# The experts' first bias moved into the last feature of the normalised rows, with stores, gathers and combines in another order

### What is the reference?

```python
x = x + A(layernorm(x), ctx);  x = x + B(layernorm(x));  x = x + C(layernorm(x), ctx);  x = x + D(layernorm(x))

def A(x, context, Wg, bg, W1, b1, W2, b2):          # E = 8, K = 2, FFN = 512
    scores, idx = top_k(context @ Wg + bg, 2)
    combine = sum(one_hot(idx, 8) * softmax(scores)[..., None], axis=-2)
    h = relu(einsum('bsd,edf->bsef', x, W1) + b1)
    y = einsum('bsef,efd->bsed', h, W2) + b2
    return einsum('bsed,bse->bsd', y, combine)

def B(x, Wg, W1, b1, W2, b2, W3, b3):               # E = 16 in 4 groups, 2 groups, top 4
    h = silu(x @ W1[e].T + b1[e]) * (x @ W3[e].T + b3[e])
    y = y + (h @ W2[e].T + b2[e]) * weight_of_expert[e]
```

### Which lines change?

The first 127 features of a normalised row are written as before and the last one is 1.0. As the features of a normalised row sum to zero, the last one is minus the sum of the others; so in the set-up the last row of each expert's W1 is subtracted from the other rows (`fold`, one f32 matmul with a matrix that is 1 on the diagonal and -1 in the last row), and b1 is loaded as the last row of the weights. ScalarE copies the result beside the staged weights and then rounds it as before. The bias matmul of `up_a`, its rows of `brows` and their way through DRAM are gone. The order of the context blocks, the stores of keys before the stores of rows, the places of the second combines of B and of its gathers among the gathers of slots change too.

```diff
@@ -48,7 +48,7 @@
...
 
-def build(nc, x, ctxT, first, early, c_kv, c_ones, a_w1, a_w2, b_w1, b_w3, b_w2, late, b_b2, c_w, d_fc1, d_fc2, d_scales, out):
+def build(nc, x, ctxT, first, early, c_kv, c_ones, a_w1, a_b1, a_w2, b_w1, b_w3, b_w2, late, b_b2, c_w, d_fc1, d_fc2, d_scales, out):
     with ExitStack() as ctx:
@@ -66,7 +66,7 @@
...
         ys_b = [nc.dram_tensor(f"b_rows{h}", (GB * BT, P), F32, kind="Internal").ap() for h in range(NH2)]
-        brow = nc.dram_tensor("bias_rows", (3, EA * FA + EA * P), BF16, kind="Internal").ap()
+        brow = nc.dram_tensor("bias_rows", (3, EA * P), BF16, kind="Internal").ap()
         brow2 = nc.dram_tensor("bias_rows2", (3, 2 * EB * P), BF16, kind="Internal").ap()
@@ -76,7 +76,7 @@
...
         region1 = sb("region1", [P, 4 * EA * FA], F32R)
-        with nc.sbuf_tensor("staged", [P, 16 * BT], F32) as staged:
+        with nc.sbuf_tensor("staged", [P, 24 * BT], F32) as staged:
             pass
@@ -178,7 +178,8 @@
...
         combT = xnt[0:EB, :]
-        BIASW = (AW + 2 * BW + EA * P) // P
+        BIASW = (2 * BW + EA * P) // P
+        less_last = sg[:, 0, 3 * P:4 * P]
         biasr, io128 = zb[:, 0, 0:BIASW], zb[:, 0, BIASW:BIASW + P]
@@ -203,6 +204,7 @@
...
         raw_hi, raw_lo = sem("raw_hi"), [sem(f"raw_lo{k}") for k in range(2)]
+        in_last, fold_mm, folded = sem("in_last"), sem("fold_mm"), sem("folded")
         bias_split, bias_out, bias_in = sem("bias_split"), sem("bias_out"), sem("bias_in")
@@ -277,10 +279,10 @@
...
         ESC = 2
-        KVB = (6, 7, 0, 1, 2, 3, 4, 5)
+        KVB = (4, 5, 0, 1, 2, 3, 6, 7)
         KAT, VAT = [4 * i + 9 for i in range(NB)], [4 * i + 11 for i in range(NB)]
         B2A, B2B = (0, 2, 4, 6), (1, 3, 5, 7)
-        CMB2 = (4, 7, 10, 13)
+        CMB2 = (6, 13, 18, 23)
         DST = (22, 23, 25, 26, 28, 29, 32)
@@ -339,6 +341,9 @@
...
 
+        def fold_buf(k):
+            return staged[:, (NRAW_A + k) * BT:(NRAW_A + k + 1) * BT]
+
         def raw_landed(k):
@@ -350,7 +355,7 @@
...
         def raw_view(k):
-            v, like = raw_buf(k)[:, 0:raw_src[k][0].shape[1]], raw_src[k][1]
+            v, like = (fold_buf(k) if k < EA else raw_buf(k))[:, 0:raw_src[k][0].shape[1]], raw_src[k][1]
             return v if len(like.shape) == 2 else v.rearrange("p (c d) -> p c d", c=like.shape[1])
@@ -392,12 +397,11 @@
...
                 load_raw(k)
+            sp.dma_start(staged[P - 1:P, NRAW_A * BT:], a_b1).then_inc(in_last, 16)
             sp.wait_ge(bias_split, 1)
-            sp.dma_start(brow[:, 0:AW].rearrange("k (p j) -> p k j", p=P), bias16[:, :, 0:AW // P]).then_inc(bias_out, 16)
-            c0 = AW // P
-            sp.dma_start(brow2.rearrange("k (p j) -> p k j", p=P), bias16[:, :, c0:c0 + 2 * BW // P]).then_inc(bias_out, 16)
-            c0 += 2 * BW // P
-            sp.dma_start(brow[:, AW:].rearrange("k (p j) -> p k j", p=P), bias16[:, :, c0:]).then_inc(bias_out, 16)
+            c0 = 2 * BW // P
+            sp.dma_start(brow2.rearrange("k (p j) -> p k j", p=P), bias16[:, :, 0:c0]).then_inc(bias_out, 16)
+            sp.dma_start(brow.rearrange("k (p j) -> p k j", p=P), bias16[:, :, c0:]).then_inc(bias_out, 16)
             for k in range(NRAW_A // 2, NRAW_A):
@@ -405,11 +409,10 @@
...
             sp.dma_start(b2b[:], b_b2).then_inc(in_late, 16)
-            sp.wait_ge(bias_out, 48)
+            sp.wait_ge(bias_out, 32)
             sp.wait_ge(cleared, 1)
-            sp.dma_start(brows[0:3, :], brow[:, 0:AW]).then_inc(bias_in, 16)
             sp.dma_start(brows[3:6, :], brow2).then_inc(bias_in, 16)
-            sp.dma_start(brows[6:9, 0:EA * P], brow[:, AW:]).then_inc(bias_in, 16)
+            sp.dma_start(brows[6:9, 0:EA * P], brow).then_inc(bias_in, 16)
             sp.wait_ge(x_got[0], 16 * NT)
@@ -431,7 +434,7 @@
...
                     sp.wait_ge(kv_mm, 2 * (i - 4) + 2)
-                u = (i + 2) % 4 * BT
+                u = i % 4 * BT
                 sp.dma_start(ctx2[:, u:u + BT], ctxT[:, b * BT:(b + 1) * BT]).then_inc(in_ctx[b % BH], 16)
@@ -497,10 +500,12 @@
...
                     load_slots(q + 2)
+                for i in range(NB):
+                    if 4 * q < VAT[i] + 2 <= 4 * q + 4:
+                        store_kv(i)
                 store_rows(q)
...
                     if 4 * q < VAT[i] + 2 <= 4 * q + 4:
-                        store_kv(i)
                         if i + 4 < NB:
@@ -572,6 +577,9 @@
...
                                  pattern=[[-1, P]], channel_multiplier=1))
+            step(g.affine_select(out=less_last, in_=ident[:], compare_op=ALU.not_equal, fill=-1.0, base=1 - P,
+                                 pattern=[[0, P]], channel_multiplier=1))
+            g.memset(wide[:, :, :, P - 1:P], 1.0)
             step(g.memset(lower[:], 1.0))
@@ -649,8 +657,8 @@
...
                     pool.wait_ge(a_sum, b - 1)
-                if b == 0:
-                    pool.wait_ge(kv_mm, 2 * NB)
+                if b < 2:
+                    pool.wait_ge(kv_mm, 2 * NB - 4 + 4 * b)
                 gather(ys_a, idx_a, b)
@@ -684,10 +692,10 @@
...
             gather_slots(4)
+            gather_slots(5)
             power(6, 7)
...
             scatter_a(4)
-            gather_slots(5)
             scatter_a(5, 0, 4)
@@ -727,13 +735,16 @@
...
             rows_b_landed(0)
+            gather_slots(QA + GB + 3)
             gather_b(0)
+            gather_slots(QA + GB + 4)
+            gather_slots(QA + GB + 5)
             gather_b(1)
-            gather_slots(QA + GB + 3)
+            gather_slots(QA + GB + 6)
             gather_b(2)
-            gather_slots(QA + GB + 4)
+            gather_slots(QA + GB + 7)
             gather_b(3)
-            for q in range(QA + GB + 5, QA + QB):
+            for q in range(QA + GB + 8, QA + QB):
                 gather_slots(q)
@@ -946,7 +957,7 @@
...
                     tt = (b % BH) * NT + t
-                    ins = v.tensor_scalar(dst[:, t * pitch:t * pitch + P], X[:, b * BT + t * P:b * BT + (t + 1) * P],
+                    ins = v.tensor_scalar(dst[:, t * pitch:t * pitch + P - 1], X[:, b * BT + t * P:b * BT + (t + 1) * P - 1],
                                           mvs[:, tt, 0:1], rstds[:, tt:tt + 1], ALU.subtract, ALU.mult)
@@ -1455,22 +1466,26 @@
...
 
-            def normal_rows(b, lo, hi):
+            def normal_rows(b, lo, hi, w):
                 i = b % BH
...
                     tt = i * NT + t
-                    ins = a.activation(wide[:, i, t, 0:P], X[:, b * BT + t * P:b * BT + (t + 1) * P], ACT.Identity,
+                    ins = a.activation(wide[:, i, t, 0:w], X[:, b * BT + t * P:b * BT + t * P + w], ACT.Identity,
                                        bias=nbias[:, tt:tt + 1], scale=rstds[:, tt:tt + 1])
...
             def table_a(b):
-                normal_rows(b, 0, NT).then_inc(row_a, 1)
+                normal_rows(b, 0, NT, P - 1).then_inc(row_a, 1)
                 eng.wait_ge(row_a, b + 1)
...
                 load_x(b)
-            for k in range(8):
+            eng.wait_ge(in_last, 16)
+            for k in range(EA):
+                eng.wait_ge(fold_mm, k + 1)
+                a.activation(fold_buf(k)[0:P - 1, :], hid_ps[k % 4][0:P - 1, :], ACT.Copy).then_inc(folded, 1)
+                eng.wait_ge(folded, k + 1)
                 split_high(k)
@@ -1522,9 +1537,9 @@
...
                             eng.wait_ge(scat, 128 * BH)
-                        normal_rows(b, 0, 2)
+                        normal_rows(b, 0, 2, P)
                     if T == APP[h][i] + 1:
-                        normal_rows(b, 2, NT).then_inc(r_xn, 1)
+                        normal_rows(b, 2, NT, P).then_inc(r_xn, 1)
                     if T == FWD[h][i]:
@@ -1763,7 +1778,15 @@
...
 
+            def fold(k):
+                eng.wait_ge(in_raw[raw_slot(k)], raw_landed(k))
+                if k >= 4:
+                    eng.wait_ge(folded, k - 3)
+                t.matmul(hid_ps[k % 4][:], less_last, raw_buf(k), start=True, stop=True).then_inc(fold_mm, 1)
+
             logits(0)
+            for k in range(EA):
+                fold(k)
             eng.wait_ge(chosen, 1)
@@ -1796,8 +1819,7 @@
...
                 e, z, js = ex_a[q][j], hid_ps[n % 2][:], slice(j * P, (j + 1) * P)
-                t.matmul(z, pick[:, 0, :], brows[:, bass.ds(e * FA, FA)], start=True, stop=False)
-                t.matmul(z, xTh[:, q % 2, js], w1h[:, bass.ds(e * FA, FA)], start=False, stop=False)
+                t.matmul(z, xTh[:, q % 2, js], w1h[:, bass.ds(e * FA, FA)], start=True, stop=False)
                 t.matmul(z, xTl[:, q % 2, js], w1h[:, bass.ds(e * FA, FA)], start=False, stop=False)
@@ -1859,7 +1881,7 @@
...
             eng.wait_ge(consts, 3)
-            eng.wait_ge(bias_in, 48)
+            eng.wait_ge(bias_in, 32)
             up_a(0)
@@ -1882,7 +1904,7 @@
...
                 for i in range(NB):
-                    b, u = KVB[i], (i + 2) % 4 * BT
+                    b, u = KVB[i], i % 4 * BT
```

(3 more changed lines are left out.)

### Where does the old version spend its time?

The page is one execution under the profiler, slowest core; times in us unless marked ns, Lnnn a source line. Parts: engine busy times, 40 slices in busy tenths (PEclk is TensorE's granted clock), DMA queues, the critical chain, the costliest instruction groups (busy, mean ns, idle before and its releaser), DMA issues.

```text
span 895.6 us, 18099 instructions
## 1 busy us (share of the span) xinstructions
PE 789.7 (88%) x5521; PEld 604.2 (67%) x5576; DVE 632.5 (71%) x1888; ACT 503.6 (56%) x976; POOL 395.8 (44%) x460
## 2 busy tenths in 40 slices
PE   3499889998988899998799899878999998998897
PEld 3478778787987687876688688645555555554675
DVE  6868544466569477779667566588888888885786
ACT  2545455565754557775366466534555555555786
POOL 6335774077000777500467740046766443445100
PEclk9999899998999899999899899989999999999899
DMA  9394377773112228202115220124455445441011
GB/s 308 117 332 135 124 237 198 232 223 110 51 49 80 68 66 334 74 22 77 42 56 146 69 61 13 58 76 123 127 148 141 130 112 161 111 118 48 12 36 48
DMA packets 96156, 104.60 MB, mean 117 GB/s; under 512 B 13401, under 2 KB 71145, under 8 KB 94780
## 3 DMA queue, kind: packets, MB, share of 16 engines
q1 hardware_dynamic: 79106, 80.77, 29.0%
q0 software_dynamic: 8608, 18.22, 8.1%
q10 hardware_dynamic: 8352, 4.46, 1.7%
HBM read 67.17 MB, written 36.23 MB: 115 GB/s over the span
## 4 chain that ended last, share of the span: by engine, by line
PE 53%; DVE 17%; POOL 10%; issue 7%; DMA 7%; ACT 3%; SPq 2%; DVEq 0%; POOLq 0%; ACTq 0%
PE y_ps L2038 4%; POOL yg L664 3%; PE y_ps L1951 3%; PE hid_ps L2014 3%; PE y_ps L1822 3%; PE hid_ps L1936 3%; PE hid_ps L2015 2%; PE hid_ps L2026 2%; PE tr_ps L2097 2%; DMA v_rows<-sg 2%; PE hid_ps L1919 2%; POOL yg L642 2%; PE tr_ps L2069 2%; PE hid_ps L1810 2%; POOL xr L634 1%
## 5 line engine op out<-in xcount | busy, mean ns | idle before, releaser
L634 POOL DMA_INDIRECT xr<-b_tokens,idx_sb x70 | 67.2, 960 | 122.1 <-DVE idx_sb L891 101.9
L1113 DVE TENSOR_TENSOR hl<-hid_ps,hh 128x512 fp32r<-128x512 f32 x78 | 53.8, 690 | 61.3 <-ACT hh L1503 60.7
L1280 DVE TENSOR_REDUCE negmax<-hid_ps 128x4 f32<-128x512 f32 x128 | 85.8, 683 | 12.0 <-PE hid_ps L2015 11.6
L1822 PE MATMUL y_ps<-region,hh 128*128 x312 | 86.1, 353 | 8.0 <-DVE hl L1113 7.8
L642 POOL DMA_INDIRECT yg<-a_rows,idx_a x64 | 61.6, 963 | 53.2 <-PE cb_ps L1899 34.1
L664 POOL DMA_INDIRECT yg<-b_rows,idx_b x64 | 61.8, 965 | 43.7 <-DMA b_rows<-yo 26.3
L1497 ACT ACTIVATE zb<-hid_ps 128x512 f32<-128x512 f32 x78 | 46.4, 595 | 57.5 <-PE hid_ps L1802 57.5
L1227 DVE TENSOR_TENSOR zb<-hid_ps,sg 128x256 f32<-128x256 f32 x70 | 29.7, 424 | 66.7 <-ACT sg L1590 41.2
L1584 ACT ACTIVATE sg<-hid_ps 128x512 f32<-128x512 f32 x70 | 41.7, 596 | 61.4 <-PE hid_ps L1921 61.3
L2015 PE MATMUL hid_ps<-region 128*128 128x512 f32 x128 | 75.6, 592 | 0.0
L1951 PE MATMUL y_ps<-region,hh 128*128 x280 | 74.7, 344 | 0.6 <-DVE hl L1238 0.6
(11 more groups left out here) (344 smaller groups left out, 2394.7 us busy)
## 6 DMA issues: line engine op xcount, KB each, us to landing
region<-k_strips SPq DMA_DIRECT2D x128, 64.0 KB
region<-k_strips SPq DMA_DIRECT2D x32, 256.0 KB, 2.9
region<-hl SPq DMA_DIRECT2D x128, 64.0 KB, 2.0
k_strips<-k_halves SPq DMA_DIRECT2D x24, 256.0 KB, 4.7
region<-nought SPq DMA_DIRECT2D x6, 1024.0 KB, 13.1
a_rows<-yo SPq DMA_DIRECT2D x20, 256.0 KB
b_rows<-yo SPq DMA_DIRECT2D x18, 256.0 KB
staged<-a_w_in SPq DMA_DIRECT2D x16, 256.0 KB, 6.8
```

The lines of the kernel that those rows point to most:

```text
L634: g.indirect_dma_start(xr[:, q % 3, j * RB:j * RB + w], None, src, bass.IndirectOffsetOnAxis(ap=rows.bitcast(U32), axis=0)).then_inc(x_got ...
L1280: v.tensor_reduce(negmax[:, s % 2, b, :], hid_ps[b % 2][:].rearrange("p (i k) -> p i k", i=HG), AX, ALU.max, negate=True).then_inc(c_max, 1)
L1822: t.matmul(y[:, c0:c0 + 2 * P], hh[:, n % 2, cs], w2a[:, bass.ds(e * (2 * FA) + c * 2 * P, 2 * P)], start=c == 0, stop=False)
```

### What were the times without the change?

| quantity | before |
| --- | --- |
| median of 3 runs | 892.51 us (890.3 to 893.62) |
| the profiled execution's own time | 897.39 us |
| its span in the profile | 895.6 us |
| TensorE matmul busy | 789.7 us (88%) |
| TensorE weight loads busy | 604.2 us (67%) |
| VectorE busy | 632.5 us (71%) |
| ScalarE busy | 503.6 us (56%) |
| GpSimd busy | 395.8 us (44%) |

### What was expected?

The prediction took TensorE, busy over 90% of the first experts' stage, as the limit there. It summed -15.5 - 5 + 3 = -17.5 us to 875 us, between 867 and 882.

### Did it help?

Run time went down by 1.5%.

| quantity | before | after |
| --- | --- | --- |
| median of 4 runs each | 891.92 us | 878.35 us (877.18 to 879.46) |
| ratio, 95% interval | | 0.9847 (0.9821 to 0.9874) |
| span of the profiled execution | 895.6 us | 875.4 us |
| matmul busy | 789.7 us | 785.0 us |
| waits of PE for the low half of the hidden rows, first experts | 7.8 us | 9.7 us |

The kernel became 13.6 us faster by the medians. The two profiled spans lie 20.2 us apart, as the profiled execution of the kernel before (897.39 us) was 5.5 us longer than its median and that of the changed kernel (877.18 us) 1.2 us shorter. So the traces show where time moves more surely than how much.

The account below looks back on a forecast made before the run.

Parts of the forecast that it names:

- The bias matmuls: First experts' stage: one bias matmul of 0.225 us less in each of 78 tiles, 17.5 us, of which 15.5 us counted.
- The orders of the first stage: First experts' stage: the reordered stores and the earlier first gather of rows were counted for nothing.
- The second experts' gathers: Second experts' stage: of 18 us that PE waits for gathered slots and a late split, 5 us expected back.
- The set-up: Set-up: the fold's eight matmuls and eight ScalarE copies make the tables end 1 to 4 us later; counted as +3 us.

### Why the time came out in the range and the reasons did not

The main cause of the gain is the order of stores and gathers, not the bias matmuls. With all the new orders alone, and all bias matmuls kept, the kernel took 880.46 us where before took 896.08 (ratio 0.9823, 0.9750 to 0.9896). With the constant feature and the fold alone it took 895.68 (0.9999, 0.9966 to 1.0032). The forecast of 875 us against a measured 878.35 rested on a large term that was nearly empty and on a term set to zero that held the gain. The two errors nearly cancelled, and that is luck.

**The bias matmuls: 15.5 us forecast, 4 us measured without the fold.** Two steps failed.

- The size of one. The forecast took 0.225 us from the distances of the modelled ends. The leanest tiles of the first experts have a period of 2.28 us with the matmul and 2.12 us without it, 0.16 us, so 78 of them make 12.5 us. Before, the next f32 weight load of 0.19 us ran beside the bias matmul (both began at 110.10 us); that part of it is exposed without the matmul is read from the rows and was not tried by itself. The Trainium skill, page TensorE: Matmul & The Clock Gate, section Step-by-step: what each phase is for, says that TensorE pulls weight loads ahead of matmuls in flight; the trace agrees, with the load and the bias matmul at the same 110.10 us.
- What a saved microsecond is worth. With the matmuls left out (and the bias missing from the result) and nothing else changed the kernel took 891.68 against 896.08 us (0.9954, 0.9921 to 0.9988). From 45.6 to 299.6 us, between the same tiles in both traces, TensorE was busy for 218.2 instead of 226.9 us and idle for 8.7 us more. From 45 to 300 us its wait for VectorE's split of the hidden rows (`hl`) grew from 7.8 to 11.2 us, its wait for the copy of the values from 4.8 to 8.4 us, and that for gathered slots from 4.2 to 5.1 us. The last two are dates set by a store and by GpSimd's queue, and in this trace they did not come earlier with a faster TensorE; why the first grew was not separated. The forecast had only the first wait in view and gave it 2 us. A part went with a lower clock: it was 0.97 instead of 1.00 from 138 to 200 us and 0.88 instead of 0.93 from 260 to 300 us, by estimate at most 4 us (0.03 x 62 + 0.05 x 40), some of it within the waits. With the new orders in place too, leaving the matmuls out moved the trace by 5.8 us and the time by 2 us by the ratios, with the wait for `hl` at 8.0 instead of 5.1 us; how much of the 12.5 us a kernel with no other wait would get was not settled.

**The orders of the first stage: "count for nothing" in the forecast, as much as the whole gain in the runs.** This step was wrong. VectorE copies each block's values into one buffer, `sg`, and must wait until the previous block's store has read it. The queue engine issued that store behind the store of the slot rows, which itself waits until a whole group of tiles is done: rows at 126.40 us, values at 127.78. VectorE stood until 132.59 us, and behind its copy stood the split that TensorE needed. With this order alone changed, the kernel took 887.39 against 895.0 us (0.9915, 0.9888 to 0.9942). With the gather of the sixth group of slots also put ahead of eight scatters, it took 882.31 (0.9875, 0.9844 to 0.9905); that gather had cost TensorE a wait of 4.2 us that ended at 101.75 us, and from 100 to 106 us its granted clock was 0.50. Behind the idle 2 us at 131.4 us four microseconds ran at a granted clock of 0.57. From 96 to 138 us the clock was 0.88 before and 1.00 after, with 212 and 300 matmul records. The forecast gave each of these orders nothing without asking who waits behind the store and behind the scatters. The Trainium skill, page TensorE: Matmul & The Clock Gate, section Architectural detail: the array is 16× 32×32, not 1× 128×128, says that VectorE's queue is strictly first in, first out; the trace agrees, as the split started at 133.20 us, only behind the copy of 132.59 us.

**The second experts' gathers: 5 us forecast, none measured.** From the first tile of the second experts to their tile 60 the changed kernel gained 0.1 us on the one before (-17.3 and -17.4 us). Before, VectorE stood 4.6 us at the second combine (to 507.79 us) and TensorE 3.5 us behind it. After, that wait is gone and a new one stands a little later:

```profile
509.12 1.66 POOL L758 TENSOR_TENSOR rstd<-veps,mhalf 128x8 f32<-128x8 f32 x1
```

```profile
510.82 1.11 DVE L808 TENSOR_SCALAR xnt<-X,mv,rstd 128x128 f32<-128x128 f32 x4 [6.36 <-POOL rstd L758]
```

```profile
513.52 0.87 PE L1958 MATMUL hid_ps<-ident,zb 128*128 128x128 f32 x3 [4.39 <-DVE hl L1249]
```

The power that attention's first normalisation needs is GpSimd's last piece behind its gathers. From the first gather of the second half to the start of that power GpSimd takes 91.0 us before (435.85 to 526.88) and 92.1 us after (417.01 to 509.12), mostly in steps of some 1.255 us a gather. The order decides where the others meet that queue, and it did not make it shorter. At tile 54 of the second experts the changed kernel was 24.9 us ahead of the one before, and at tile 60 it was 17.4 us ahead. That an earlier power or a later normalisation would keep the 7.5 us is argued from these rows and wasn't tried.

**The set-up: 3 us forecast.** The size held: the first tile is 2.4 us later in the changed kernel, and the fold alone costs some 4 us against the kernel that only leaves the matmuls out (ratios 0.9999 and 0.9954). The path held too: ScalarE's eight copies and splits followed each other at 1.15 us each and ended at 25.5 us where they had ended at 17.6, and the slack of 4.6 us took most of it. What the forecast did not have is the clock: from 28 to 52 us it was 0.51 of full speed with the fold and 1.00 before. What that costs was not tried by itself.

So the whole, at tile 60 of the second experts in the traces: the orders give -13.6 us, and matmuls and fold together 3.8 us more (-17.4). The measured times can't tell those 3.8 us from zero (0.9847 for the whole change, 0.9823 for the orders alone).

### What carries over to other kernels?

A busy share of over 90% does not mean that the time of an instruction taken from that engine comes off the kernel: here 78 matmuls of some 0.16 us each brought 4 us of 12.5. First list the dates that the engine meets and does not set, such as a store that frees a single buffer or a serial queue of gathers. A store that frees a buffer should not be queued behind a store that waits for later work. Where gathers on one serial queue are the limit, reordering them can move the stall to whoever is now last, as it did here; follow every consumer behind the moved ones, the small ones too.

### What was not expected of the hardware?

- A short wait of TensorE was followed by a low clock: behind 2.0 us idle at 131.4 us came 4 us at a granted clock of 0.57, that is mostly at 1.2 GHz, the lower of the two levels, after the engine had been busy and then idle for those 2 us. With the stores of keys and values alone put first, TensorE's waits fell by 6.0 us from 45 to 300 us (4.8 for the copies and 1.7 for gathered slots less, 0.5 for the split more) and the kernel's time by 7.6 us; the interval of that time (5.2 to 10.0 us) does not show that the difference is more than noise.
- Two idle times of much the same length had different clocks behind them. In the set-up of the kernel before TensorE had nothing to do from 12.0 to 19.4 us, then waited 10.2 us, and the granted clock stayed at 1.00. With the fold it was busy from 12.82 to 22.55 us and then waited 9.1 us, and from 28 to 52 us the clock was 0.51.
- A bf16 matmul of 512 columns ahead of one with f32 weights cost 0.16 us and not 0.22, with the f32 weight load of 0.19 us beside it.
